# A GNN kernel: scale and residual addition of the second edge stage fused into twelve VectorE instructions, and a product cut in three

**Trace summary.** One profiled execution on the slowest core, in us unless ns is written; L12 is line 12 of the kernel. 1 busy time (PEld: TensorE's weight loads), 2 busy tenths in 40 slices (PEclk: granted clock), 3 DMA queues, 4 the chain that ended last, 5 costly groups with the idle time before them and its releaser, 6 DMA issues. The chain is left out here.

```text
span 3099.2 us, 39223 instructions
## 1 busy us (share of the span) xinstructions
PE 2157.1 (70%) x11956; PEld 1688.1 (54%) x11956; DVE 2217.7 (72%) x5529; ACT 1060.2 (34%) x1964; POOL 2375.1 (77%) x1774
## 2 busy tenths in 40 slices
PE   1026555555555555418989988888889888699997
PEld 0026545444544454416766666666667666466664
DVE  4289877777777777607777777777777777378888
ACT  0001000000000000014545445444444544288887
POOL 7707888888888888755788888888888888578888
PEclk9996555555555555559999999999999999699998
DMA  9959877778777766646777777776777776456664
GB/s 237 237 161 199 167 161 163 162 157 166 164 161 156 149 134 135 121 97 151 177 179 175 163 173 172 172 172 161 177 164 170 173 171 146 97 165 208 207 208 157
DMA packets 1036086, 516.47 MB, mean 167 GB/s; under 512 B 540544, under 2 KB 998336, under 8 KB 1035880
## 3 DMA queue, kind: packets, MB, share of 16 engines
q1 hardware_dynamic: 764616, 372.57, 45.7%
q0 software_dynamic: 144256, 77.17, 18.0%
q10 hardware_dynamic: 127008, 64.23, 7.3%
HBM read 269.97 MB, written 243.84 MB: 166 GB/s over the span
## 5 line engine op out<-in xcount | busy, mean ns | idle before, releaser
L296 PE MATMUL sums<-xg,weigh 128*128 128x64 f32 x1960 | 439.2, 421 | 503.1 <-ACT ms L319 442.5
L252 POOL DMA_INDIRECT table<-ms,sidx x392 | 619.3, 1580 | 217.4 <-issue 116.1
L540 POOL DMA_INDIRECT state<-ms,sidx x392 | 654.1, 1669 | 171.8 <-issue 118.5
L296 PEld LDWEIGHTS sums<-xg,weigh 128*128 128x128 f32 x1960 | 423.9, 330 | 538.5 <-issue 442.3
L364 DVE TENSOR_SCALAR weigh<-rowp,key,ew 128x128 f32<-128x128 f32 (+3 forms) x784 | 426.4, 603 | 254.3 <-PE rowp L284 214.6
L526 POOL DMA_INDIRECT box<-table,node_dst x392 | 391.8, 999 | 128.7 <-issue 115.2
L242 POOL DMA_INDIRECT xg<-in_x,node_src x392 | 386.8, 987 | 120.8 <-issue 107.3
L370 DVE SCALAR_TENSOR_TENSOR seen<-rowp,key,earlier 128x128 f32<-128x128 f32 (+3 forms) x784 | 384.4, 544 | 49.3 <-issue 34.3
L319 ACT ACTIVATE ms<-sums 128x256 f32<-128x256 f32 x98 | 37.5, 383 | 1007.8 <-DMA table<-ms,sidx 972.8
L731 DVE SCALAR_TENSOR_TENSOR leaky<-z_p,bz,leaky 128x512 f32<-128x512 f32 x294 | 219.6, 747 | 173.1 <-ACT leaky L652 102.2
L573 PE MATMUL z_p<-turned_s,wz 128*128 128x512 f32 x588 | 319.5, 626 | 13.5 <-ACT turned_s L646 11.2
(11 more groups left out here) (93 smaller groups left out, 3536.7 us busy)
## 6 DMA issues: line engine op xcount, KB each, us to landing
box<-table SPq DMA_DIRECT2D x97, 768.0 KB
joins<-weigh ACTq DMA_DIRECT2D x98, 640.0 KB
weigh_in<-joins SPq DMA_DIRECT2D x98, 640.0 KB
table<-rows SPq DMA_DIRECT2D x97, 512.0 KB
pair<-state SPq DMA_DIRECT2D x97, 512.0 KB, 3.8
xin<-in_x SPq DMA_DIRECT2D x97, 256.0 KB
state<-y SPq DMA_DIRECT2D x97, 256.0 KB
out<-y SPq DMA_DIRECT2D x97, 256.0 KB, 2.2
```

Source lines behind the costliest of these rows:

```text
L252: pool.indirect_dma_start(out=table[:, :], out_offset=bass.IndirectOffsetOnAxis(ap=sidx[0][:, i:i + 1], axis=0), in_=ms[k % MR][:, b, :], ...
L296: last = pe.matmul(sums[k % 2][:, a * D:(a + 1) * D], block_of(0, k, b)[:, a * P:(a + 1) * P], xg[:, k * WT + b, :], start=b == a, stop=b ...
L540: pool.indirect_dma_start(out=state[:, :], out_offset=bass.IndirectOffsetOnAxis(ap=sidx[1][:, at:at + 1], axis=0), in_=ms[k % SM][:, b, :] ...
```

**Timings so far.**

| | before |
|---|---|
| time, median of 3 | 3103.67 us (3100.92 to 3106.22) |
| the profiled execution, time and span | 3100.95 us, 3099.2 us |
| GpSimd (POOL) busy | 2375.1 us, 77% |
| VectorE (DVE) busy | 2217.7 us, 72% |
| TensorE (PE) busy | 2157.1 us, 70% |
| ScalarE (ACT) busy | 1060.2 us, 34% |
| product `box<-box`, 128x768, x98 | 93.7 us, 957 ns each |
| leak `leaky<-z_p,bz,leaky`, 128x512, x294 | 219.6 us, 747 ns each |
| scatter `state<-ms,sidx`, x392 | 654.1 us, 1669 ns each |
| gather `box<-table,node_dst`, x392 | 391.8 us, 999 ns each |

**Task.**

```python
# first layer, aggregated = segment_sum(x[src] * edge_weight, dst)
out = act(x * aggregated @ W1 + b1) + act(aggregated @ W2 + b2)      # act = leaky relu, slope 0.2
out = out * rsqrt(max(sum(out * out), 1e-12))
x = layernorm(x + out)
# second layer, its messages
messages = gelu(gelu(x[dst] @ W1p + b1p) @ W2p + b2p) * edge_weight
agg = segment_sum(messages, src)
```

**Modification.** The two instructions `scale` (`y = o_p * root`, all 12 groups at once, between the second and third leak) and `add_rows` (`y = y + x`, after the normalisation) are replaced by `scale_and_add`: 12 scalar_tensor_tensor instructions, one a group of 64 columns, each reading `o_p` in PSUM, the root as a scalar for each partition, and x from the box. They stand where `add_rows` stood. `outputs` now waits for `added` where it waited for `scaled`. The product of aggregate and x is issued in three parts of four groups, each with its own increment, and each `turn` waits for its part.

```diff
@@ outputs, turn (TensorE)
-                            if q == 0:
-                                pe.wait_ge(multiplied, i + 1)
+                            pe.wait_ge(multiplied, n + 1)
...
                                 pe.wait_ge(leaked, 3 * i + 3)
-                                wait(pe, scaled, i)
+                                wait(pe, added, i)
                                 wait(pe, squared, i)
@@ multiply (VectorE)
-                            dve.tensor_tensor(box[s][:, :, 1, :], box[s][:, :, 1, :], box[s][:, :, 0, :], ALU.mult).then_inc(multiplied, 1)
+                            for q in range(3):
+                                at = slice(4 * q, 4 * q + 4)
+                                dve.tensor_tensor(box[s][:, at, 1, :], box[s][:, at, 1, :], box[s][:, at, 0, :], ALU.mult).then_inc(multiplied, 1)
@@ scale, add_rows (VectorE)
-                        def scale(i):
+                        def scale_and_add(i):
+
                             s = i % SY
                             wait(dve, stored[s], 16 * (i // SY))
                             wait(dve, nt_up, i - SY + 1)
-                            dve.tensor_tensor(halves(y[s][:, :, :]), banks(o_p, D), halves(wide(root[i % 2][:, 0, :])), ALU.mult
-                                              ).then_inc(scaled, 1)
-
-                        def add_rows(i):
-                            s = i % SY
-                            dve.wait_ge(scaled, i + 1)
-                            dve.tensor_tensor(y[s][:, :, :], y[s][:, :, :], box[i % SB][:, :, 2, :], ALU.add).then_inc(added, 1)
+                            for r in range(R):
+                                b, g = r // (R // 2), r % (R // 2)
+                                last = dve.scalar_tensor_tensor(out=y[s][:, r, :], in0=o_p[:, b, g * M8:g * M8 + D],
+                                                                scalar=root[i % 2][:, 0, r:r + 1], in1=box[i % SB][:, r, 2, :],
+                                                                op0=ALU.mult, op1=ALU.add)
+                            last.then_inc(added, 1)
@@ the order of a round on VectorE
                             of(t, 1, leak, 0)
                             of(t, 1, leak, 1)
-                            of(t, 2, scale)
                             of(t, 1, leak, 2)
                             of(t, 3, normalize)
-                            of(t, 2, add_rows)
+                            of(t, 2, scale_and_add)
                             of(t, 0, multiply)
```

More of the change, by code:

```diff
@@ L470, in second_edges @@
                     "multiplied", "turned", "turned_in", "z_up", "sloped", "leaked", "o_up"))
-                squared, summed_o, squared_y, summed_y, guarded, chain, scaled, added, normed = (sem(f"{q}1") for q in (
-                    "squared", "summed_o", "squared_y", "summed_y", "guarded", "chain", "scaled", "added", "normed"))
+                squared, summed_o, squared_y, summed_y, guarded, chain, added, normed = (sem(f"{q}1") for q in (
+                    "squared", "summed_o", "squared_y", "summed_y", "guarded", "chain", "added", "normed"))
                 nt_up, nt_in, mixed, gelu1, mixed2, gelu2, summed, taken, preset = (sem(f"{q}1") for q in (
```

**Effect.** Slower: a run takes 12.5% more time than it did.

| | before | after |
|---|---|---|
| median | 3104.29 us (3100.92 to 3108.2, 8 runs) | 3492.17 us (3488.57 to 3494.72, 8 runs) |
| ratio, 95% interval | | 1.1248 (1.1236 to 1.126) |
| span of the profiled execution | 3099.2 us | 3489.3 us |

The kernel became 12.5% slower: 388 us, or 3.96 us in each of the 98 rounds of the second edge stage.

A forecast was written before the change was run, and what follows sets the result against it. It took GpSimd's scatters and gathers and a close 12.89 us loop through outputs as the limits. Wait 2.4 plus clock 0.5 made 2.9 us in 98 rounds, 284 us: 3388 us, range 3290 to 3490.

The forecast's parts named there:

- Direction and path: Second edge stage: the loop beside GpSimd's round, 12.89 us, grows 2.4 us a round; chance of slower 0.91.
- The wait: VectorE, second leak to outputs: 2.32 us becomes 4.7, with the twelve instructions at 2.4 in all.
- Nothing in the loop gives it back: Loop from outputs to outputs: the 2.4 us a round stay in full; only GpSimd's round gets slack.
- The clock at 0.5 us a round: TensorE at outputs, behind its idle gap: a lower granted clock adds 0 to 1.7 us a round, 0.5 taken.
- The low stretch seen ahead of the prediction: TensorE in the profile before: behind a shorter gap, the granted clock was 0.50 for a while.
- The smaller hope: GpSimd's scatters held up less by VectorE: some tenths of a microsecond a round; 0.3 in the faster case, 3075 us, faster 0.05.

**Why the prediction missed the size.**

The main cause, first. The fused instructions stand behind the third leak and the normalisation on VectorE, and outputs (the products into `o_p`) waits for them. So in each round TensorE idles 2.67 us ahead of outputs, its granted clock falls to half, and it stays there for about 8 of 17.1 us (an estimate from the mean clock of 0.77; 10 us in the longer rounds). With the gap filled by products that nobody reads, and all else left as in the kernel after, the clock was 1.00 and the kernel took 3201.5 us instead of 3492.2: 291 of the 388 us, three quarters, are the lower clock. The other 97 us are what the longer wait costs, net of what the loop gave back.

Point by point:

- **Direction and path: right.** The prediction said that a loop of 12.89 us (outputs, square, evictions, leaks, outputs) runs close beside GpSimd's round, and that the change lengthens it. After the change GpSimd's scatters wait 439.7 us for that loop, where they had waited 40.2 us, 37.7 of them once.
- **The wait: right.** It forecast 4.7 us from second leak to outputs, against 2.32; the trace shows 4.68. The twelve instructions were put at 2.4 us and take 2.3.
- **"Nothing in the loop gives it back": wrong.** The 12.89 us were read as a loop without slack. That was one round; the mean round before was 13.1 us and GpSimd set it, so the loop had some 0.2 us to spare, and in many rounds the product of aggregate and x waited for GpSimd's gathers (139.2 us over the kernel), and TensorE waited behind outputs for that product. In the round read, square started 4.21 us after outputs. After the change the product waits for nothing (no idle time ahead of it from 1400 to 2600 us), and with the gap filled square started 2.90 us after outputs, round after round: 1.31 us less than in the round read, about 1.0 less than the mean of 3.9 us before. The cut product is not what shortens this step: cut alone, it left the step near 4.1 us in most rounds, while a kernel as before with 4 unread products behind outputs showed 3.01.
- **The clock at 0.5 us a round: the step that failed.** It was bounded by 1.7 us, on outputs alone. Measured, it is 2.97 us a round (3492.17 less 3201.52, over 98 rounds). Outputs alone took 5.35 us for 2.86 in the longer rounds, and the low stretch reaches past outputs over the turns (1.06 for 0.60 us each) and the products behind. The low stretch seen ahead of the prediction lasted some 3 us behind a single gap; in the new order it comes in every round and lasts about 8 us, up to 10.

The sum by these terms: 2.36 of wait, less 1.31 given back, plus 2.97 for the clock, 4.02 us a round, against 3.96 measured. That it comes so close is partly luck, as 1.31 and the 12.89 us beneath it are of one round. By the means over the stage, from outputs to the second leak it was 10.7 us before and 9.3 us with the gap filled; that makes 1.4 given back and a sum of 3.9 us.

That a smaller gap can be enough was shown by moving the one scaling instruction behind the normalisation in the kernel before, with nothing fused: second leak to outputs 3.24 us, a gap of 1.24 us, a clock of 0.72 to 0.74, and 3422.2 us. The same kernel with that gap filled took 3152.3 us. But the length of a gap does not decide alone: with only the product cut in three, TensorE waited 1.30 us for a copy of ScalarE in a round, its clock stayed at 1.00, and the kernel took 3088.7 us. What makes the difference stays open. The Trainium skill, page "TensorE: Matmul & The Clock Gate", section "HAM oscillation — how this bites in real kernels", tells of a kernel whose waits let TensorE's clock fall in every tile, so that the penalty is paid every tile. This kernel agrees: outputs took more than 3.8 us in round after round, against 2.89 at the full clock, and the clock of the stage was 0.76 to 0.78.

The number of instructions was not the trouble. With the same twelve placed between first and second leak, where VectorE had idled, the kernel took 3115.0 us, 0.27% above before. Behind the normalisation the twelve and the rest of the change add 70 us to what the moved scaling does (3492.2 against 3422.2).

The smaller hope, that GpSimd's scatters would be held up less, came true only in part. The product in three parts alone gave 3088.7 us, 0.5% faster. But in the kernel after a scatter that starts 0.13 us behind the cut product takes 2.40 us, against 1.57 for one that meets nothing, 0.83 us more for 1.08 us of product: the three parts run back to back and no hold ends between them. What counts is which of the two starts first: in the kernel before a scatter that started 0.36 us ahead of the whole product took 1.58 us. Another scatter, which starts in the middle of the twelve fused instructions (one input of theirs in PSUM), takes 1.62 us, as the first of a round does anyway. The Trainium skill, page "GPSIMD Engine Reference", section "1. Specifications", says that GpSimd shares its SBUF interfaces with VectorE and contends with instructions that have two SBUF inputs. The 2.40 us and the 1.62 us in the kernel after agree with that.

**What to carry to other kernels.**

Ask of every wait that is moved where the waiting engine will stand idle, and for TensorE what the granted clock does there: one instruction moved, which made outputs wait 0.9 us more behind a gap of 1.24 us, cost 317 us here, about 3.2 us a round, and 270 us of it went with the gap filled. Look at the clock in the trace rather than at the length of the gap, as one of 1.30 us in another order cost no clock. When a fused form replaces two instructions, place it by its reader in the engine's order: its place in the round decided between 0.3% and 12.5% slower. Unread products in TensorE's gap are a cheap test of how much of a loss is clock and how much is wait.

**What was not expected of the hardware.**

- The fall of the clock does not follow the length of the gap. Gaps of 1.24 and 2.67 us a round gave nearly the same clock over the stage (0.72 to 0.74, and 0.76 to 0.78), and TensorE then worked up to 8 us without a break before the full clock returned. With the product in three parts alone, a gap of 1.30 us left it at 1.00, and the clock of that stage was 0.96 to 0.99.
- ScalarE could read the last result of the 12 products of outputs 2.9 us after their start in some rounds and some 4.2 us in others, at the full clock. With the twelve fused instructions placed early it went with what TensorE did behind outputs: 2.9 us where other work followed at once, 4.2 to 4.3 us where it had to wait. But with the product cut in three and nothing else changed, the step took 4.1 us in most rounds in which other work followed at once. And behind the 10 products into `ffo`, in the kernel after and with an idle TensorE, ScalarE began 0.03 us after their modelled end. What makes the difference stays open.
